# Relative-position scores as a band of 94 columns, in a reordered mixture-of-attention stage

**Profile.** How to read it: one execution, slowest core, us unless ns; L and a number is a source line. 1 busy time by engine, 2 the same in 40 slices (tenths; PEclk the granted TensorE clock), 3 DMA queues, 4 the chain that set the end, 5 groups by cost and what they waited for, 6 DMA issues and landing times.

```text
span 2005.7 us, 40625 instructions
## 1 busy us (share of the span) xinstructions
PE 1869.5 (93%) x15072; PEld 1542.9 (77%) x15072; DVE 1175.1 (59%) x3027; ACT 779.7 (39%) x1697; POOL 344.0 (17%) x342
## 2 busy tenths in 40 slices
PE   6688999999999999999999999999999999999987
PEld 5566878778787877878788787887878787787867
DVE  3637566475656747565574646647565674756544
ACT  2234343344433344344344333434433344434322
POOL 1112021121202112121121202112120211212110
PEclk8579999999999999999999999999999999999988
DMA  3321312323131222312223131232313123230222
GB/s 102 94 72 48 104 32 71 82 80 92 48 95 45 74 82 76 91 44 79 62 80 84 49 102 37 74 82 80 92 46 93 49 74 82 76 95 29 78 51 60
DMA packets 154126, 144.74 MB, mean 72 GB/s; under 512 B 70753, under 2 KB 141802, under 8 KB 149866
## 3 DMA queue, kind: packets, MB, share of 16 engines
q1 hardware_dynamic: 152042, 136.84, 25.2%
q10 hardware_dynamic: 1920, 5.31, 0.8%
HBM read 109.60 MB, written 32.51 MB: 71 GB/s over the span
## 4 chain that ended last, share of the span: by engine, by line
PE 53%; issue 21%; DVE 11%; DMA 4%; POOL 4%; ACT 3%; SPq 2%; DVEq 0%; POOLq 0%; ACTq 0%
PE pa L718 7%; PE pa L734 6%; PE pa L619 4%; PE pa L632 3%; PE pa L519 3%; PE pa L678 2%; PE pa L645 2%; PE p_up L543 2%; SPq L410 2%; PE pa L472 2%; PE pa L507 2%; PE p_acc L557 2%; DMA rel_scratch<-sr 2%; PE p_up L544 2%; PE p_up L545 2%
## 5 line engine op out<-in xcount | busy, mean ns | idle before, releaser
L906 ACT ACTIVATE hid_hi<-gated 128x324 fp32r<-128x324 f32 x256 | 120.3, 470 | 214.9 <-PE p_acc L560 136.3
L557 PE MATMUL p_acc<-hid_hi,w_hi 128*128 128x324 f32 x512 | 193.2, 377 | 4.5 <-DVE hid_lo L1230 3.5
L1104 POOL TENSOR_TENSOR scores_room<-scores_room,s2max 108x486 f32<-108x486 f32 x128 | 128.3, 1002 | 328.9 <-DVE s2max L1319 328.9
L1230 DVE SCALAR_TENSOR_TENSOR hid_lo<-gated,hid_hi 128x324 fp32r<-128x324 f32 x256 | 174.2, 680 | 14.8 <-ACT hid_hi L906 14.8
L793 PE MATMUL pa<-turns,ctxT 128*108 128x256 f32 x768 | 175.2, 381 | 0.5 <-ACT ctxT L1009 0.5
L543 PE MATMUL p_up<-xn_hi,w_hi 128*128 128x324 f32 x512 | 174.4, 341 | 0.0
L1262 DVE SCALAR_TENSOR_TENSOR gated<-p_up,ff_b,gate 128x324 f32<-128x324 f32 x256 | 140.7, 550 | 53.2 <-PE p_up L545 38.8
L734 PE MATMUL pa<-krel,qeT 128*108 128x242 f32 x768 | 163.5, 369 | 0.0
L1370 DVE COPY sr<-pa 108x484 f32<-108x484 f32 x64 | 42.3, 661 | 206.4 <-PE pa L734 206.4
L544 PE MATMUL p_up<-xn_hi,w_lo 128*128 128x324 f32 x512 | 161.4, 315 | 0.0
L545 PE MATMUL p_up<-xn_lo,w_hi 128*128 128x324 f32 x512 | 160.3, 313 | 0.0
(11 more groups left out here) (170 smaller groups left out, 3843.0 us busy)
## 6 DMA issues: line engine op xcount, KB each, us to landing
gate<-gate_scratch SPq DMA_DIRECT2D x224, 162.0 KB, 3.4
rel_scratch<-sr SPq DMA_DIRECT2D x64, 407.5 KB
turns<-moa_qw_in SPq DMA_DIRECT2D x16, 1024.0 KB, 6.8
turns<-moa_ow_in SPq DMA_DIRECT2D x16, 1024.0 KB, 4.9
xT<-x_in SPq DMA_DIRECT2D x16, 588.0 KB, 5.1
turns<-alibi_in SPq DMA_DIRECT2D x16, 410.1 KB
scores_room<-rel_scratch SPq DMA_DIRECT2D x128, 51.3 KB
out<-src ACTq DMA_DIRECT2D x16, 324.0 KB
```

Source lines behind the costliest of these rows:

```text
L557: mm(p_acc[m][:, 0:GT], w2_hi[:, e, cols], hid_hi[:, e % 2, :], start=(e == 0), stop=False)
L1104: nc.gpsimd.tensor_tensor(s1[:, b % 2, c], s1[:, b % 2, c], s1max[:, b % 2, c].unsqueeze(2).broadcast_to((PT, NP, T)), ALU.subtract).then_ ...
L1230: V.scalar_tensor_tensor(hid_lo[:, e % 2, :], gated[:, e % 2, :], 0.0, hid_hi[:, e % 2, :].bitcast(F32), ALU.max, ALU.subtract).then_inc(h ...
```

**Starting point.**

| what | before |
|---|---|
| median of 3 runs | 2005.21 us (2003.06 to 2005.55) |
| the profiled execution's own time | 2007.51 us |
| its span | 2005.7 us |
| mean granted TensorE clock | 0.965 |
| TensorE busy (PE) | 1869.5 us, 93% of the span |
| VectorE busy (DVE) | 1175.1 us, 59% |
| ScalarE busy (ACT) | 779.7 us, 39% |
| GpSimd busy (POOL) | 344.0 us, 17% |
| DMA queue of SyncE | 136.84 MB, 25.2% of 16 engines' span |

**Task.**

```python
gates = _topk_gates(x @ gate_w, KA)                       # 2 of 8 experts
q = (einsum('bsd,edh->bseh', x, q_w) + q_b) * HD ** -0.5  # 8 experts, 128 wide
k = x @ k_w + k_b
v = x @ v_w + v_b
scores = einsum('bqeh,bkh->beqk', q, k)
rel_s = einsum('bqeh,rh->beqr', q, rel_table)             # 129 relative positions
rel_idx = clip(pos[None, :] - pos[:, None], -64, 64) + 64
scores = scores + take_along_axis(rel_s, rel_idx[None, None], axis=-1)
p = softmax(scores, axis=-1)
ctx = einsum('beqk,bkh->bqeh', p, v)
out = einsum('bqeh,ehd,bqe->bqd', ctx, o_w, gates) + einsum('bqe,ed->bqd', gates, o_b)
```

**Modification.** Rows are ordered query by query with the eight experts inside, so a tile is 14 queries x 8 experts, 112 rows; six tiles start at queries 0, 27, 54, 13, 40 and 67 and overlap in three queries. Fourteen neighbouring queries meet only 94 relative positions, so one matmul has 94 columns of keys (13 of them not used) and 94 of positions, 188 in all. The skewed rows come back in eight transfers a sequence, one for each expert. The gates go through DRAM straight from their first layout. The second normalisation is made later; the stores and returns on the queue, the units and the two halves of the patches are placed anew.

```diff
+QW = 14
+Q0 = [27 * i + 13 * h for h in range(2) for i in range(3)]
+NW = T + QW - 1
+KW = 2 * NW
+P2 = EA * QW
+FILL_PROJ, FILL_LN = 2, 6
+SR_FILLS = (1, 0, 1, 1)
...
-                    for e, q, tile, row, rows in PIECES:
-                        skewed = bass.AP(tensor=rel_dram, offset=(b * EA * T + e * T + q) * RW + T - 1 - q,
-                                         ap=[[RW - 1, rows], [EA // 2 * T * RW, 2], [1, T]])
-                        sp.dma_start(relb[row:row + rows, b, tile:tile + NP // 2 + 1:NP // 2, :],
-                                     skewed).then_inc(relb_in[b].sem, 16)
+                    for e in range(EA):
+                        skewed = bass.AP(tensor=rel_dram, offset=b * NP * P2 * NW + e * NW + QW - 1,
+                                         ap=[[EA * NW - 1, QW], [P2 * NW, NP], [1, T]])
+                        sp.dma_start(relb[e:P2:EA, b, :, :], skewed).then_inc(relb_in[b].sem, 16)
...
+                fill(SR_FILLS[0])
+                rel_store(0)
+                rel_store(1)
+                sp.wait_ge(gates1_dve.sem, gates1_dve.at(g, 1))
+                sp.dma_start(gate_dram.ap().rearrange("b t e -> t b e"), gates1[:, :, :]).then_inc(gates_out.sem, 16)
+                rel_back(0)
+                sp.wait_ge(gates_out.sem, gates_out.at(g, 16))
...
+                fill(SR_FILLS[1])
+                rel_store(2)
+                rel_back(1)
+                fill(SR_FILLS[2])
+                rel_store(3)
+                rel_back(2)
+                fill(SR_FILLS[3])
+                rel_back(3)
+                fill(7)
...
-                fill(1)
+                fill(FILL_PROJ)
                 pe.wait_ge(y1_dve.sem, y1_dve.at(g, NB))
...
                         for i in range(2):
-                            last = mm(pa[n % 4][0:PT, i * KW:(i + 1) * KW],
-                                      qeT[:, b, (2 * j + i) * PT:(2 * j + i + 1) * PT], krel[:, b, :],
+                            q0 = Q0[2 * j + i]
+                            keys, offsets = krel[:, b * T:b * T + NW], GT + T - QW - q0
+                            both = bass.AP(tensor=keys.tensor, offset=keys.offset,
+                                           ap=[keys.ap[0], [offsets - b * T, 2], [1, NW]])
+                            last = mm(pa[n % 4][0:P2, i * KW:(i + 1) * KW],
+                                      qeT[:, b, q0 * EA:(q0 + QW) * EA], both,
                                       start=True, stop=True)
...
+                fill(SR_FILLS[0])
+                s2_scores(0)
+                fill(SR_FILLS[1])
+                s2_scores(1)
+                gates1_transposed()
+                s2_scores(2)
+                pe.wait_ge(g1T_act.sem, g1T_act.at(g, 1))
+                fill(SR_FILLS[2])
+                s2_scores(3)
+                fill(SR_FILLS[3])
...
+                    patches(g + 1, (0,))
+                pe.wait_ge(sr_act.sem, sr_act.at(g, 2 * NB))
+                pe.wait_ge(gates_in.sem, gates_in.at(g, 32))
+                mm(pa[3][0:P2, 0:NB * NP], gate_rows[:, :], ident[0:NB * NP, 0:NB * NP],
+                   start=True, stop=True).then_inc(gp_ps.sem, 1)
+                if do_next:
+                    patches(g + 1, (1,))
...
+                for b in range(2):
+                    p2_transposes(b)
+                    fill(1)
+                    ctx_product(b, 0)
+                    ctx_product(b, 1)
+                    fill(1)
                 pe.wait_ge(moa_ow_in.sem, moa_ow_in.at(g, 16))
                 moa_output(0)
+                p2_transposes(2)
+                fill(1)
+                ctx_product(2, 0)
+                half()
+                ctx_product(2, 1)
+                half()
+                p2_transposes(3)
+                moa_output(1)
...
-                    A_(qeT[:, :, e * T:(e + 1) * T], pa[(e + 3) % 4][:, 0:GT].rearrange("p (b t) -> p b t", b=NB),
+                    A_(qeT[:].rearrange("p b (t e) -> p b t e", e=EA)[:, :, :, e], pa[(e + 3) % 4][:, 0:GT].rearrange("p (b t) -> p b t", b=NB),
...
+                def once_and_scores():
+                    if do_b:
+                        dve.wait_ge(out_free.sem, out_free.at(gb, 16))
+                    normalise_once(h_res, src)
+                    fill(SR_FILLS[0])
+                    s2_out(0)
```

More of the change, by code:

```diff
@@ L51 @@
 BIG = 1e30
[L52 to L58, removed]
+FIRST_STEPS, BODY_STEPS = 2, 37
+FILL_PROJ, FILL_LN = 2, 6
+SR_FILLS = (1, 0, 1, 1)
 RING, DIRECT = 3, 2
@@ L135, in build @@
         nT = sb("nT", [128, DC, GT])
-        scores_room = sb("scores_room", [PT, NB * NP * T])
-        s1 = scores_room[:].rearrange("p (s c i t) -> p s c i t", s=2, c=DC, i=NP)
+        scores_room = sb("scores_room", [P2, NB * NP * T])
+        s1 = scores_room[0:PT].rearrange("p (s c i t) -> p s c i t", s=2, c=DC, i=NP)
         p1T = sb("p1T", [T, NH * T])
@@ L146, in build @@
         q1 = qe_flat[:, DC * GT:(DC + 1) * GT]
-        krel = sb("krel", [128, NB, KW])
+        krel = sb("krel", [128, GT + RW])
         v2 = sb("v2", [T, NB, HD])
@@ L154, in build @@
         sr_q8 = sb("sr", [128, NB, NP, KW])
-        sr = sr_q8[0:PT]
+        sr = sr_q8[0:P2]
         q8 = sr_q8[:].rearrange("p b e t -> p (b e t)")[:, 0:DC * HR * GT].rearrange("p (c b h) -> p c b h", c=DC, b=NB)
@@ L162, in build @@
         relb = scores_room[:].rearrange("p (b i t) -> p b i t", b=NB, i=NP)
[L163 to L167, removed]
+        gate_pairs = sb("gate_pairs", [P2, NB, NP])
+        s2max = sb("s2max", [P2, NB, NP])
+        s1max = s2max[0:PT].rearrange("p (s c) i -> p s c i", s=2)
+        s2fac = sb("s2fac", [P2, NB, NP])
+        p2T = p1T[:, 0:NP * P2]
         ctxT = sb("ctxT", [128, EA, GT])
@@ L181, in build @@
         y_rec = qe_flat[:, (DC + 1) * GT + 4 * DC * T:(DC + 1) * GT + 6 * DC * T].rearrange("p (i m t) -> p i m t", i=2, m=DC)
-        gate_rows = ctxT[0:NB * NP].rearrange("p e t -> p (e t)")[:, EA * GT - PT:EA * GT]
+        gate_rows = ctxT[0:NB * NP].rearrange("p e t -> p (e t)")[:, EA * GT - P2:EA * GT]
         rel = ctxT[:].rearrange("p e t -> p (e t)")[:, EA * GT - NREL:EA * GT]
@@ L212, in build @@
         p_acc = [bank(f"p_acc{i}") for i in range(2)]
-        rel_dram = nc.dram_tensor("rel_scratch", [NB, EA * T, RW], F32, kind="Internal")
+        rel_dram = nc.dram_tensor("rel_scratch", [NB, NP, P2, NW], F32, kind="Internal")
         gate2_dram = nc.dram_tensor("gate2_scratch", [EF, GT], F32, kind="Internal")
-        gate_dram = nc.dram_tensor("gate_scratch", [NB, EA, T], F32, kind="Internal")
+        gate_dram = nc.dram_tensor("gate_scratch", [NB, T, EA], F32, kind="Internal")
         w_first = signal("w_first")
@@ L238, in build @@
         rel_out = [signal(f"rel_out{b}", 16) for b in range(NB)]
-        relb_in = [signal(f"relb_in{b}", 16 * len(PIECES)) for b in range(NB)]
+        relb_in = [signal(f"relb_in{b}", 16 * EA) for b in range(NB)]
         gates_out = signal("gates_out", 16)
-        gates_in = signal("gates_in", 16)
+        gates_in = signal("gates_in", 32)
         out_free = signal("out_free", 16)
@@ L415, in body, with rel_store @@
                 sp.dma_start(turns[:, :], A["moa_qw"]).then_inc(moa_qw_in.sem, 16)
-                fill(1 + FILL_LN + 1)
+                fill(FILL_PROJ + FILL_LN + 1)
                 sp.wait_ge(qe_ps.sem, qe_ps.at(g, EA))
                 sp.dma_start(turns[:, :], A["moa_ow"]).then_inc(moa_ow_in.sem, 16)
-                for b in range(NB):
+                def rel_store(b):
                     sp.wait_ge(sr_act.sem, sr_act.at(g, 2 * b + 2))
                     sp.wait_ge(sr_dve.sem, sr_dve.at(g, 2 * b + 2))
[L423 to L435, removed]
@@ L436, in body @@
-                rel_back(NB - 1)
-                fill(FILL_S2 + 2 * NB)
+                    sp.dma_start(rel_dram.ap()[b].rearrange("i p r -> p i r"), sr[:, b, :, NW:KW]).then_inc(rel_out[b].sem, 16)
+                fill(SR_FILLS[0])
[4 more added lines that the diff above has]
+                rel_back(0)
@@ new lines, in body @@
+                sp.wait_ge(gates_out.sem, gates_out.at(g, 16))
+                for h in range(2):
+                    rows = slice(3 * NB * h, 3 * NB * (h + 1))
+                    sp.dma_start(gate_rows[rows, :], bass.AP(tensor=gate_dram, offset=Q0[3 * h] * EA,
+                                                         ap=[[T // 3 * EA, 3 * NB], [1, P2]])).then_inc(gates_in.sem, 16)
+                fill(SR_FILLS[1])
+                rel_store(2)
+                rel_back(1)
+                fill(SR_FILLS[2])
@@ L465, in transpose_tiles, with patches @@
                     yield last
-            def patches(g):
+            def patches(g, chunks=range(DC)):
                 pe.wait_ge(x_in.sem, x_in.at(g, 16))
-                for m in range(DC):
+                for m in chunks:
                     for c in range(PC):
@@ L691, in body @@
                     pe.wait_ge(w_late.sem, W_LATE)
```

(202 more changed lines are left out.)

12 lines of the change are left out of this document (removed).

**Effect.** Change in run time: +5.9%.

The changed kernel takes 2123.14 us (2121.36 to 2125.23, four runs) against 2004.92 us for the kernel before; the ratio is 1.0591, 95% interval 1.0576 to 1.0605. The forecast was 1,960 us.

What follows compares the result with a forecast made beforehand. TensorE, busy 93% of the span, was taken to bound the kernel; 2.2 - 0.2 + 0.7 = 2.7 us a step over 16 steps, 43 us in all, gave 1,960 us, range 1,928 to 1,995.

Steps and rivals of the forecast that it cites:

- Fewer columns, 2.2 us a step: Scores of the mixture on TensorE: 188 columns instead of 242 save 158 ns, about 2.2 us a step over 48 matmuls.
- The gap around the projection shrinks by 0.7 us a step: TensorE's 1.4 us idle around projection and norm: second expert unit and deferred second normalisation take about half, 0.7 us a step.
- The wider rows give back 0.2 us a step: Transposes and context products, 112 rows a tile instead of 108, cost about 0.2 us a step, 3 us in all.
- Eight at that rate add 1 us: Return of skewed rows: six transfers take 2.92 us to issue; eight instead of six at that rate add 1 us.
- The gap at the softmax of the mixture stays in size: TensorE's 1.4 us idle there was expected unchanged: less work between scores and first transpose, but eight return transfers instead of six.
- The way to the other side: Eight issues a sequence hold the queue, softmaxes come late, TensorE waits over 3 us more a step: about 2,015 us; slower 0.10.

**Why the prediction was wrong.**

The main cause: the returned rows of one expert land on every eighth partition, and a DMA to such a destination takes SyncE's queue 0.79 us to issue, not 0.39. Letting the same transfers land on neighbouring partitions, with nothing else altered (which leaves out that each row meets its own scores), brought the kernel from 2123.14 to 2007.05 us, the whole slowdown of 118 us but for 2.

- **Fewer columns, 2.2 us a step: right.** The matmuls of the scores stand 0.161 instead of 0.204 us apart, 2.1 us a step for 48 of them.
- **The gap around the projection shrinks by 0.7 us a step: right in size.** In the one step shown, TensorE is idle 0.6 us instead of 1.4 us there.
- **The wider rows give back 0.2 us a step: about right, and no matter.** With one return a sequence the median transpose takes 259 ns instead of 256 and the median context product 446 instead of 436; for 24 and 16 of them that is 0.2 us a step. Their busy time over the run grows by 3.7 and 5.3 us, 0.6 us a step.
- **"Eight at that rate add 1 us": the step that failed.** The rate, 2.92 us for six, came from transfers to neighbouring partitions. At a step of eight partitions eight took 6.65 to 7.09 us, so a sequence took about 4 us more instead of 1. And there are four sequences behind each other on one queue: 27.0 us a step, where the old returns took 2.92 + 3.07 + 5.28 = 11.3 us. TensorE has no work to cover that: its waits for the scaled scores and the gates went from 5.8 to 131.4 us.
- **The gap at the softmax of the mixture stays in size: wrong even at the cheap rate.** With neighbouring partitions the issues took 4.38 + 3.71 + 7.43 = 15.5 us a step, and TensorE still waited 66.8 us for the scaled scores against 4.3 us before. With one return a sequence, and the skew left out, the wait was 22.6 us, the granted clock 0.976 instead of 0.963, and the time 1933.54 instead of 2007.05 us. So the gain was there, and larger than forecast: 62 us between the changed and the old kernel with one return each, where the forecast had 43. The issues of eight cheap returns ate it.
- **The way to the other side was named but undersized.** It was priced at over 3 us of waiting more a step and 2,015 us; the waits for the scaled scores and the gates grew by 7.9 us a step. Between the changed kernel and its form with one return, whose matmuls are the same, lie 188 us of span: TensorE is idle 236.1 instead of 113.2 us, 123 us more, and busy 65 us longer for the same work. After an idle 5 us its matmuls stood 0.27 instead of 0.16 us apart, in a stretch with a granted clock of 0.84; over the run the clock was 0.941 against 0.976. The forecast counted waits and no clock.

The Trainium skill, "DMA: Bandwidth & Descriptors", section "Issuing engines are not separate DMA queues", says that the time to initiate a DMA is usually small beside the DMA itself. This trace differs: an issue took 0.79 us, and the sum that needs all eight returns began 1.5 us after the last issue had ended; 32 such issues a step were the largest line of the chain that ended last, 14% of the span. The Trainium skill, "Perfetto Trace Analysis", section "DMA Instruction — HWDGE (DVE, Sync)", says that the reported span of such an instruction covers the making of its descriptors and not the moving of its data; the trace agrees, as that sum began only 1.5 us after the reported end.

What stays open: why a step makes the issue long. That the six runs of a row lie side by side in the destination is not it (with gaps between them the issue stayed at 0.79 us and the time at 2122.01 us, in one run). Nor was it tried how many issues a sequence the new order can cover: with one, TensorE still waited 22.6 us for the scaled scores, with eight cheap ones 66.8 us.

**What to carry to other kernels.**

A DMA's price on the issuing queue can depend on the shape of its destination and not on its bytes: here equal bytes took 0.39 us at a partition step of one and 0.79 us at a step of two or eight. So read the issue rows of a transfer with the same partition step before pricing a new one, lay tiles out so that a transfer lands on neighbouring partitions, and ask whether one transfer can do the work of eight. Where several transfers in turn share one queue, add up the issues of the whole stage and set them against the work that covers them; the last one to land counts, and so does what queues behind. And a new wait on TensorE can cost more than itself: here 123 us more of idle time came with 65 us more of busy time for the same matmuls, some of which ran at the lower clock.

**What the runs showed of the hardware that was not expected.**

- The issue of a DMA to 14 partitions at a step of two or of eight took 789 ns (median), at a step of one 392 ns, with the same bytes, runs and source. One transfer with all 112 rows, without the skew, took 305 ns:

```profile
L411 SPq DMA_DIRECT2D scores_room<-rel_scratch x64: 304/305/523, 110.6 to 1849.1; - x64
```

- ScalarE's eviction of the expert queries, 128 x 324 elements, took 854 ns on average when it wrote every eighth element and 532 ns when it wrote neighbouring ones in the kernel before. TensorE's matmuls waited for it 0.9 us in the whole run and its weight loads 6.9 us, though the last eviction of a step stands on the chain (990.90 us, 0.92 us). Its copy of the context with a stride of eight on the read side took 434 ns for 312 elements a partition and 456 ns for 336, against 443 ns for 324 before.

```profile
L1017 ACT ACTIVATE qeT<-pa,moa_qb 128x324 f32<-128x324 f32 x128 | 109.3, 854 | 65.4 <-PE pa L726 65.4
```
